# A rotation table spread by a matmul, one load for the projection weights, and three projections moved among the first scores

## The chip, the cores and the metric

The kernel runs on the 8 cores of one Trainium2 chip. Each core works on 4 of the 32 batches, with no exchange between cores; the weights and tables are the same tensors for all of them. The metric is device time in microseconds of the slowest core.

## The reference

One gated block of cross attention and a mixture of experts, in fp32:

```python
# x, c: (32, 64, 256) = batch, channel, time
q, k, v = split_heads(Wq @ layernorm(x) + bq), split_heads(Wk @ c + bk), split_heads(Wv @ c + bv)   # 8 heads of 8
q, k = rotary(q), rotary(k)            # t * cos(pos) + swap_halves(t) * sin(pos)
p = softmax(q @ k.T / sqrt(8))
x = x + tanh(g_xattn) * (Wo @ (p @ v) + bo)
y = sum over the top 2 of 8 experts of w_e * (W3[e] @ (silu(W1[e] @ n) * (W2[e] @ n)))   # n = layernorm(x)
x = x + tanh(g_ffn) * y
```

The layer norms go over the time axis of 256, and so the experts take a row of 256 times as their vector.

## The kernel before

A core has 4 batches of 64 channels, taken as 2 pairs of 128 partitions ("batch 0" and "batch 1" below are the pairs 0 and 1). Each pair has 16 heads, which go in 4 groups of 4 heads: 8 groups in all, numbered n = 0 to 7. For each group `stack_k(n)` and `stack_q(n)` gather the group's K and Q by selection matmuls, `copy_q` or `copy_kq` brings them to SBUF (`kqS`), and the four heads' K are put on separate partitions of `kM` (`mask_k`): for group 0 by ScalarE and VectorE out of PSUM, for the others by four small DMAs on SP. `score(n, h)` is then one head's scores (two matmuls), `row_max` on VectorE their negated row maxima, `add_max` adds these to Q's stack, `copy_qm` brings that to SBUF, and `score_t(n, h)` computes the scores again, transposed and with the maximum taken off, for the exponential on ScalarE. `weigh` is the product with V. Then come the output projection, the second layer norm, and the experts.

Every engine has one list of instructions, written out by hand, with semaphores between the lists; an engine takes its own list in order. To keep fp32 precision on the faster matmul type, K and Q are split in a rounded high part (`kq_hi`, ScalarE) and a low part (`kq_lo`, VectorE for batch 0, POOL for batch 1), each with its own selection matmul.

The start, to which the change belongs:

- SP (L236 to L240) loads batch 0's x and context (`xc`), `tab` (weights of K, the cosine and sine tables of 128 x 256 each, 5 columns of biases), `tab_q` (weights of Q), batch 1's `xc`, and `tab_l` (weights of V and of the output, gates), and then four pieces of the experts' weights. Behind these in its list stand the mask moves of the groups (L255).
- TensorE (L458 to L489) runs 11 warm-up matmuls on zeros (L283), waits for `tab`, projects batch 0's K, runs 3 warm-ups, projects batch 0's Q, batch 1's K (into the PSUM bank `aux`) and both batches' V (into `pv_bank`, L302), and then stacks group 0 and goes on to its scores. A projection has two halves (L288), as the rotation needs K and K with its halves swapped.
- VectorE does the layer norm of batch 0, waits for `tab`, and does `rotate()` (L736 to L745): per K and Q two products with the tables, out of PSUM and with the bias added, and a sum; then the two low parts. Then group 0's row maxima (L776).
- ScalarE sets ones in the three buffers of `kM` (`ones`, L632, four operations per buffer), builds the selection matrices (`select`, L640), rounds batch 0's K (L654) and Q (L658), copies batch 1's K out of PSUM with its bias (`copy_rope`, L565), and makes group 0's masks and copies.
- POOL clears buffers (`kM[:, 2]`, `sel_r`, and `vE` in `clear_v`), computes the inverse roots of the layer norms, and rotates batch 1.

`rope[0]` counts VectorE's steps of `rotate()`: 3 (`ROPE_K`) when the rotated K is there, 6 (`ROPE_Q`) when Q is, 7 when Q's low part is.

Of the kernel before, what the change touches and what calls it, by code (L numbers as in the profile page):

```python
# [17 lines left out]
F32 = mybir.dt.float32  # L18
F32R = mybir.dt.float32r
BF16 = mybir.dt.bfloat16  # L20
U32 = mybir.dt.uint32
ALU = mybir.AluOpType
ACT = mybir.ActivationFunctionType
AX = mybir.AxisListType
# [2 lines left out]
B_ALL, C, T = 32, 64, 256  # L27
B = B_ALL // CORES
HEADS, KCH = 8, 8
E, HID = 8, 176  # L30
P = 128
# [20 lines left out]
DEN = 2 * KCH  # L52


A_WK = 0
A_COS = A_WK + 2 * P
A_SIN, A_BIAS = A_COS + T, A_COS + 2 * T
A_ALL = A_BIAS + 5

Q_WQ = 0  # L60
Q_ALL = Q_WQ + 2 * P

L_WV = 0
L_IOTA = L_WV + P
# [2 lines left out]
L_ALL = L_GATES + 2  # L67
# [12 lines left out]
UP_ALL = up_at(UP_LOADS)  # L80


def rope_tables():
    inv = np.float32(1.0) / np.power(np.float32(10000.0), np.arange(0, KCH, 2, dtype=np.float32) / np.float32(KCH))
    f = np.arange(T, dtype=np.float32)[:, None] * inv.astype(np.float32)[None, :]
    f = np.concatenate([f, f], axis=-1)
    sign = np.where(np.arange(KCH) < KCH // 2, -1.0, 1.0).astype(np.float32)
    cos = np.tile(np.cos(f).T, (P // KCH, 1))
    sin = np.tile((np.sin(f) * sign).T, (P // KCH, 1))
    return np.concatenate([cos, sin], axis=1).astype(np.float32)  # L90


def build(nc, xc_in, table, table_q, late, w_up, w_down, out):
    xc_d = xc_in.rearrange("(n b) c t -> n (b c) t", b=2)
    o_d = out.rearrange("(n b) c t -> n (b c) t", b=2)
    with ExitStack() as stack:
        def sb(name, shape, dt=F32):
            return stack.enter_context(nc.sbuf_tensor(name, shape, dt))
# [4 lines left out]
        def sem(name):  # L103
            return stack.enter_context(nc.semaphore(name))
# [1 line left out]

        xc = sb("xc", [P, PAIRS, 2, T])
        xt, ct = xc[:, :, 0, :], xc[:, :, 1, :]
        tab, tab_q, tab_l = sb("tab", [P, A_ALL]), sb("tab_q", [P, Q_ALL]), sb("tab_l", [P, L_ALL])
        wkq = [tab[:, A_WK:A_WK + 2 * P], tab_q[:, Q_WQ:Q_WQ + 2 * P]]  # L110
        cosT, sinT = tab[:, A_COS:A_COS + T], tab[:, A_SIN:A_SIN + T]
        bias = [tab[:, A_BIAS + i:A_BIAS + i + 1] for i in range(5)]
        iota8 = tab_l[:, L_IOTA:L_IOTA + E]
        wo, gts, wv = tab_l[:, L_WO:L_WO + C + 1], tab_l[:, L_GATES:L_GATES + 2], tab_l[:, L_WV:L_WV + P]
        ident = sb("ident", [P, P])[:]
# [51 lines left out]

        x_in = [sem("x_in0"), sem("x_in1")]
        ident_made = sem("ident_made")
        tab_in, tab_q_in, late_in = sem("tab_in"), sem("tab_q_in"), sem("late_in")  # L170
        up_in = [sem(f"up_in{i}") for i in range(UP_LOADS)]
        dn_in = [sem(f"dn_in{i}") for i in range(DN_LOADS)]
        stored = sem("stored")
# [29 lines left out]
            sem("h_turned"), sem("hi_done"), sem("lo_done"), sem("down_done"), sem("out_ready"))  # L203


        WARM_START, WARM_X, WARM_K, WARM_Q = 11, 3, 1, 1
        UP_EARLY, GATE = 4, 12
        ROPE_K, ROPE_Q, ROPE_1 = 3, 6, 6

# [23 lines left out]

        @block.sync
        def _(sp):
            sp.dma_start(xc[:, 0].rearrange("p i t -> p (i t)"), xc_d[0]).then_inc(x_in[0], 16)  # L236
            sp.dma_start(tab[:], table).then_inc(tab_in, 16)
            sp.dma_start(tab_q[:], table_q).then_inc(tab_q_in, 16)
            sp.dma_start(xc[:, 1].rearrange("p i t -> p (i t)"), xc_d[1]).then_inc(x_in[1], 16)
            sp.dma_start(tab_l[:], late).then_inc(late_in, 16)  # L240

            def load_up(i):
                if i >= RAW:
                    sp.wait_ge(up_split, 1 + i - RAW)
                sp.dma_start(load_raw(i), up_piece(w_up, i)).then_inc(up_in[i], 16)

            def mask_k(n):

                sp.wait_ge(q_copied, n + 1)
                if n < KBUF:  # L250
                    sp.wait_ge(k_ones, GH * KBUF)
                if n >= KBUF:
                    sp.wait_ge(scored_t, 4 * (n - KBUF) + 4)
                for j in range(GH):
                    sp.dma_start(kM[kM_rows(j), n % KBUF, j, :].bitcast(F32), kqS[kM_rows(j), n % 2, 1, :].bitcast(F32)).then_inc(k_moved[n - 1][j], 16)  # L255

            def load_down(i):
                sp.wait_ge(up_split, 1 + UP_LOADS + i - RAW)
                sp.dma_start(load_raw(UP_LOADS + i), dn_piece(w_down, i)).then_inc(dn_in[i], 16)

            for i in range(UP_EARLY):
                load_up(i)
            mask_k(1)
            for n in range(2, GROUPS):
                mask_k(n)
                i = UP_EARLY + n - 2
                if i < UP_LOADS:
                    load_up(i)
                else:
                    load_down(i - UP_LOADS)  # L270
            for i in range(UP_EARLY + GROUPS - 2 - UP_LOADS, DN_LOADS):
                load_down(i)
            for p in range(PAIRS):
                sp.wait_ge(out_ready, p + 1)
                sp.dma_start(o_d[p], res[:, p, :]).then_inc(stored, 16)
            sp.wait_ge(stored, 16 * PAIRS)

        @block.tensor
        def _(pe):
            def warm(n, to=s_bank[0]):  # L280

                for _ in range(n):
                    pe.matmul(to[:], zeros_b[:, 0:P], zeros_b[:], start=True, stop=True)  # L283

            def project(i, r, src, to, done):


                pe.matmul(to[:, r * T:(r + 1) * T], wkq[i][:, r * P:(r + 1) * P], src, start=True, stop=True).then_inc(done, 1)  # L288

            def project_k(p, to):  # L290
                pe.wait_ge(x_in[p], 16)
                for r in range(2):
                    project(0, r, ct[:, p, :], to, k_proj)
# [5 lines left out]
            def project_v(p):  # L299
                pe.wait_ge(late_in, 16)  # L300
                for s in range(TC):
                    mm = pe.matmul(pv_bank[:, p * T + s * P:p * T + (s + 1) * P], ct[:, p, s * P:(s + 1) * P], wv,  # L302
                                   start=True, stop=True)
                mm.then_inc(v_proj, 1)
# [152 lines left out]

            pe.wait_ge(zeros_ready, 1)  # L458
            warm(WARM_START)
            pe.wait_ge(tab_in, 16)  # L460
            project_k(0, st_bank[0])
            warm(WARM_X)
            pe.wait_ge(tab_q_in, 16)
            for r in range(2):
                project_q(0, st_bank[1], r)
            project_k(1, aux)
            project_v(0)
            project_v(1)
            warm(WARM_K)
            stack_k(0)  # L470
            warm(WARM_Q)
            stack_q(0)
# [1 line left out]
            stack_q(1)  # L474
            score(0, 0)
            score(0, 1)
            pe.wait_ge(rope[0], 5)
            for b in range(2):
                mm = pe.matmul(st_bank[1][b * C:(b + 1) * C, 0:1], wo[:, 0:C], wo[:, C:C + 1], start=True, stop=True)
            mm.then_inc(bv_projected, 1)  # L480
            score(0, 2)
            score(0, 3)
            stack_k(2)
            stack_q(2)
            for r in range(2):
# [74 lines left out]
        def _(act):  # L560
# [68 lines left out]
            def ones(buf, done, j):  # L629
                act.wait_ge(*done)  # L630
                rows = slice(Q * j, Q * j + Q)
                nc.scalar.activation(kM[rows, buf, j, :], kM[rows, buf, (j + 1) % GH, :].bitcast(F32),  # L632
                                     ACT.Identity, bias=1.0).then_inc(k_ones, 1)
# [11 lines left out]
                ones(0, (k_zeroed, 1), j)  # L645
            for j in range(GH):
                ones(2, (k_zeroed2, 1), j)
            select(0, slice(0, 3, 2))
            select(1, slice(0, 4, 3))
            select(2, slice(1, 3))  # L650
            for j in range(GH):
                ones(1, (k_zeroed, 2), j)
            act.wait_ge(rope[0], ROPE_K)
            nc.scalar.activation(kq_hi[:, 0, 0, :], rot_a[:, 0, 0, :], ACT.Identity).then_inc(k_hi0, 1)  # L654
            act.wait_ge(late_in, 16)
            nc.scalar.activation(tg[:], gts[:], ACT.Tanh).then_inc(tanh_g, 1)
            act.wait_ge(rope[0], ROPE_Q)
            nc.scalar.activation(kq_hi[:, 0, 1, :], rot_a[:, 0, 1, :], ACT.Identity).then_inc(q_hi0, 1)  # L658
            copy_rope(0, 0)
            mask_k(0, 0)  # L660
            copy_q(0)
            mask_k(0, 1)
            mask_k(0, 2)
            copy_kq(1)
            copy_rope(0, 1)
            act.wait_ge(tanh_g, 1)
            nc.scalar.activation(tgh[:], tg[:, 1:2], ACT.Identity, scale=0.5).then_inc(tanh_g, 1)
            copy_kq(2)
# [49 lines left out]
        def _(dve):  # L718
# [166 lines left out]
            norm_moments(0)  # L885
            nc.vector.memset(kM[:, 1].bitcast(F32), 0.0).then_inc(k_zeroed, 1)
            norm_x(0)
            dve.wait_ge(tab_in, 16)
            rotate()
            mask_k(0, 3)  # L890
            nc.vector.tensor_copy(ident_r[:], ident).then_inc(ident_ready, 1)
# [74 lines left out]
        def _(pool):  # L966
# [52 lines left out]
                                        ALU.subtract).then_inc(dn_split, 1)  # L1019

            nc.gpsimd.memset(powers[:], -0.5).then_inc(pool_consts, 1)
            nc.gpsimd.memset(ident, 0.0).then_inc(ident_made, 1)
            pool.wait_ge(ident_made, 1)
            nc.gpsimd.affine_select(ident, ident, [[-1, P]], ALU.not_equal, 1.0, 0, 1).then_inc(ident_made, 1)
            nc.gpsimd.memset(sel_r[:].bitcast(F32), 0.0).then_inc(sel_zeroed, 1)
            nc.gpsimd.memset(kM[:, 2].bitcast(F32), 0.0).then_inc(k_zeroed2, 1)  # L1026
            clear_v(0)
            pool.wait_ge(pool_consts, 1)
            inverse_root(0, ln1, root1, mv, veps, rstd)
            pool.wait_ge(x_normed[0], 1)  # L1030
            clear_v(1)
            inverse_root(1, ln1, root1, mv, veps, rstd)
            norm_x(1)
# [90 lines left out]
```

## Time and profile before

| | us |
|---|---|
| three runs | 81.97, 83.18, 83.39 (median 83.18) |
| profiled execution | 81.5 |
| its span on the slowest core (core 3) | 79.7 |
| spans of the eight cores | 78.5 to 79.7 |
| TensorE busy | 72.0 (90% of the span) |
| VectorE, ScalarE, POOL busy | 56.9, 44.4, 46.1 |

The span goes from a core's first instruction to its last; the device time of the same execution has 1.8 us around it. A busy share is an average over stages with different limits: on core 3 TensorE is the busiest engine, but in the first microseconds it waits for loads and runs matmuls on zeros, which count as busy.

### The profile page before, as it was taken

Reading aid. Unit: us, or ns where it says so; the run is one execution under the profiler, and the core shown is the slowest. Engines: PE = TensorE matmul, PEld = TensorE weight load, DVE = VectorE, ACT = ScalarE, POOL = GpSimd, SP = SyncE. Lnnn points to the kernel's source line nnn. Section 1 sums busy time; section 2 is a strip of 40 time slices with the busy share of each in tenths; the row PEclk is TensorE's granted clock in tenths of the full one; section 3 lists DMA queues with packets and bytes.
Section 4 is the critical chain, followed back from the end, with each engine's and each line's share of the span. In section 5 each row is a group of like instructions: output and inputs, shape, how many; then the busy total and the mean of one; then the engine's idle time right before and its main releaser. Section 6 shows DMA issues by size and latency. Waiting matters only on the chain.

```text
span 79.7 us, 1659 instructions; the slowest of 8 cores (78.5 to 79.7 us)
## 1 busy us (share of the span) xinstructions
PE 72.0 (90%) x544; PEld 58.3 (73%) x544; DVE 56.9 (71%) x140; ACT 44.4 (56%) x96; POOL 46.1 (58%) x58
## 2 busy tenths in 40 slices
PE   4976997987899999999899999999989999999960
PEld 1324895866878787786666469876979999999950
DVE  4462988967594849794999764879998888297520
ACT  6989559387987867687656592702233312243200
POOL 6986007969999999999996452009599600000000
PEclk9999999999999999999999999999999999999999
DMA  0958980010342535251607900000000000001001
GB/s 0 277 110 305 295 284 35 12 37 25 61 177 49 185 51 184 53 183 30 203 25 223 319 0 12 0 0 0 0 0 0 8 0 0 0 0 66 0 0 66
DMA packets 3751, 6.53 MB, mean 82 GB/s; under 512 B 640, under 2 KB 1824, under 8 KB 3744
## 3 DMA queue, kind: packets, MB, share of 16 engines
q1 hardware_dynamic: 3744, 6.44, 27.5%
q8 instruction: 4, 0.07, 0.3%
q14 instruction: 3, 0.02, 0.1%
HBM read 5.49 MB, written 0.26 MB: 72 GB/s over the span
## 4 chain that ended last, share of the span: by engine, by line
PE 66%; DVE 13%; DMA 11%; issue 4%; ACT 2%; SPq 0%; DVEq 0%
PE pv_bank L384 9%; PE s_bank L346 9%; PE st_bank L370 8%; PE s_bank L406 8%; DMA tab<-in_table_dram 7%; PE stk_bank L406 6%; PE aux L453 5%; PE pv_bank L453 5%; DMA kM<-kqS 4%; DVE mpl L776 4%; PE st_bank L288 4%; PE st_bank L443 2%; DVE h L866 2%; PE stk_bank L356 2%; DVE oT L785 2%
## 5 line engine op out<-in xcount | busy, mean ns | idle before, releaser
L776 DVE TENSOR_REDUCE mpl<-s_bank 128x2 fp32r<-128x512 f32 x32 | 20.9, 685 | 6.9 <-PE s_bank L346 6.4
L599 ACT ACTIVATE probs<-st_bank 128x512 f32<-128x512 f32 x32 | 18.6, 597 | 6.8 <-PE st_bank L370 6.0
L346 PE MATMUL s_bank<-kM,kqS 128*128 128x256 f32 x64 | 13.9, 302 | 1.3 <-DVE mpl L776 0.8
L1009 POOL TENSOR_TENSOR wup_lo<-w_raw,wup_hi 128x704 fp32r<-128x704 f32 (+1 forms) x8 | 13.6, 1704 | 0.7
L370 PE MATMUL st_bank<-qM,kM 128*128 128x256 f32 x64 | 13.4, 291 | 0.5 <-ACT qM L593 0.5
L346 PEld LDWEIGHTS s_bank<-kM,kqS 128*128 128x128 f32 x64 | 9.8, 189 | 2.6 <-issue 2.1
L370 PEld LDWEIGHTS st_bank<-qM,kM 128*128 128x128 f32 x64 | 9.9, 189 | 1.8 <-ACT qM L593 1.0
L384 PE MATMUL pv_bank<-probs,vE 128*32 128x256 f32 x128 | 8.6, 385 | 0.0
L1018 POOL TENSOR_TENSOR wdn_lo<-w_raw,wdn_hi 128x704 fp32r<-128x704 f32 x4 | 6.8, 1698 | 1.8 <-DVE oT L792 1.5
L624 ACT ACTIVATE hT_hi<-st_bank 128x512 fp32r<-128x512 f32 (+1 forms) x6 | 3.4, 562 | 7.0 <-PE st_bank L443 6.9
L283 PE MATMUL s_bank<-zeros_b 128*128 128x512 bf16 x16 | 5.9, 513 | 1.2 <-DVE zeros_b L881 1.2
L1005 POOL TENSOR_SCALAR wup_hi<-w_raw 128x704 fp32r<-128x704 f32 (+1 forms) x8 | 6.3, 787 | 0.1
L1014 POOL TENSOR_SCALAR wdn_hi<-w_raw 128x704 fp32r<-128x704 f32 x4 | 3.1, 779 | 5.4 <-DVE oT L792 5.3
L384 PEld LDWEIGHTS pv_bank<-probs,vE 128*32 128x32 f32 x128 | 3.3, 109 | 2.5 <-ACT probs L599 0.2
L632 ACT ACTIVATE kM<-kM 32x256 fp32r<-32x256 f32 x12 | 5.0, 413 | 0.4 <-POOL kM L1026 0.2
L617 ACT ACTIVATE rot_a<-s_bank 128x352 f32<-128x352 f32 x4 | 1.8, 462 | 5.5 <-PE s_bank L406 5.5
L283 PEld LDWEIGHTS s_bank<-zeros_b 128*128 128x128 bf16 x16 | 1.9, 127 | 3.9 <-issue 2.4
L874 DVE TENSOR_TENSOR hT_lo<-st_bank,hT_hi 128x512 fp32r<-128x512 f32 (+1 forms) x6 | 3.8, 639 | 1.2 <-ACT hT_hi L624 1.2
L969 POOL TENSOR_SCALAR veps<-mv 128x1 f32<-128x1 f32 x4 | 0.9, 224 | 6.5 <-DVE mv L725 4.3
L406 PE MATMUL s_bank<-wup_hi,xT_hi 128*128 128x352 f32 (+1 forms) x16 | 4.2, 342 | 0.0
L406 PE MATMUL stk_bank<-wup_hi,xT_hi 128*128 128x352 f32 x16 | 4.2, 341 | 0.0
L406 PE MATMUL s_bank<-wup_hi,xT_lo 128*128 128x352 f32 (+1 forms) x16 | 3.9, 324 | 0.0
(142 smaller groups left out, 169.0 us busy)
## 6 DMA issues: line engine op xcount, KB each, us to landing
w_raw<-in_w_up_dram SPq DMA_DIRECT2D x6, 352.0 KB, 3.8
w_raw<-in_w_down_dram SPq DMA_DIRECT2D x4, 352.0 KB, 4.2
w_raw<-in_w_up_dram SPq DMA_DIRECT2D x2, 356.0 KB, 7.6
kM<-kqS SPq DMA_DIRECT2D x28, 24.0 KB
xc<-in_xc_dram SPq DMA_DIRECT2D x2, 256.0 KB, 4.8
tab<-in_table_dram SPq DMA_DIRECT2D x1, 386.5 KB, 5.4
out_dram<-res SPq DMA_DIRECT2D x2, 128.0 KB, 1.7
tab_q<-in_table_q_dram SPq DMA_DIRECT2D x1, 128.0 KB, 5.6
```

The lines of the kernel that those rows point to most:

```text
L283: pe.matmul(to[:], zeros_b[:, 0:P], zeros_b[:], start=True, stop=True)
L346: mm = pe.matmul(s_bank[h % 2][:, t * T:(t + 1) * T], kqS[:, n % 2, 0, t * P:(t + 1) * P], kM[:, n % KBUF, h, :], start=True, stop=True)
L370: mm = pe.matmul(st_bank[h % 2][:, s * T:(s + 1) * T], kM[:, n % KBUF, h, s * P:(s + 1) * P], qM[:, n % 2, :], start=True, stop=True)
L384: mm = pe.matmul(pv_bank[Q * j:Q * j + Q, 0:T], vE[:, p, s, e, b * GH + j, :], probs[:, n % 2, j, s, :], start=(e == 0 and s == 0), stop=( ...
L406: mm = pe.matmul(to, a[i](k), b[j](k), start=(first and n == 0 and k == 0), stop=(last and n == 2 and k == KD - 1))
L453: mm = pe.matmul(y_bank[p][:, 0:T], a[:, j % HBUF, i * P:(i + 1) * P], w[:, b0 + i, :], start=(b0 + i == 0 and m == 0), stop=(b0 + i == FC ...
L599: nc.scalar.activation(probs[:, n % 2, h, :, :].rearrange("p s t -> p (s t)"), st_bank[h % 2][:], ACT.Exp, scale=SCALE).then_inc(exp_done, 1)
L632: nc.scalar.activation(kM[rows, buf, j, :], kM[rows, buf, (j + 1) % GH, :].bitcast(F32), ACT.Identity, bias=1.0).then_inc(k_ones, 1)
L776: nc.vector.tensor_reduce(mpl[:, n % 2, :, Q * h + MROW:Q * h + MROW + 1].rearrange("p t o -> p (t o)"), s_bank[h % 2][:].rearrange("p (t ...
L1005: nc.gpsimd.tensor_scalar(up_piece(wup_hi, i), load_raw(i), 1.0, 0.0, ALU.mult, ALU.add).then_inc(up_rounded, 1)
L1009: nc.gpsimd.tensor_tensor(up_piece(wup_lo, i), load_raw(i), up_piece(wup_hi, i).bitcast(F32), ALU.subtract).then_inc(up_split, 1)
L1018: nc.gpsimd.tensor_tensor(dn_piece(wdn_lo, i), load_raw(UP_LOADS + i), dn_piece(wdn_hi, i).bitcast(F32), ALU.subtract).then_inc(dn_split, 1)
```

## The change

The cosine and sine tables are no longer loaded as 128 rows of fp32. Their 8 different rows come as three bf16 terms each (24 rows), beside a 24 x 128 matrix of zeros and ones, and one bf16 matmul spreads and adds them into the bank `aux`, from which ScalarE copies them to `rot_t`. The weights of K and Q and the biases come in one load, `wp`. TensorE's list has 6 warm-ups, the spreading matmul, 2 warm-ups, batch 0's K, 1 warm-up, Q, and 8 warm-ups; batch 1's key projection and the two V projections go between group 0's scores. ScalarE's and POOL's lists are put in another order: `ones(1)` goes behind the rounding of batch 0's K, `copy_rope(0, 0)` and the tanh of the gates behind group 1's copy, POOL clears `kM[:, 2]` first and `vE` later.

```diff
+TERMS = 3
+S_SEL = 0
+S_ROT = S_SEL + P
+S_ALL = S_ROT + 2 * T
+W_BIAS = 4 * P
+W_ALL = W_BIAS + 5
...
+        rot24, wp, tab_l = sb("rot24", [TERMS * KCH, S_ALL], U16), sb("wp", [P, W_ALL]), sb("tab_l", [P, L_ALL])
+        rot_t = sb("rot_t", [P, 2, T])
+        cosT, sinT = rot_t[:, 0, :], rot_t[:, 1, :]
...
-        WARM_START, WARM_X, WARM_K, WARM_Q = 11, 3, 1, 1
+        WARM_START, WARM_R, WARM_X, WARM_Y, WARM_Q = 6, 2, 1, 8, 1
...
         @block.sync
+            sp.dma_start(rot24[:], rotation).then_inc(rot_in, 16)
             sp.dma_start(xc[:, 0].rearrange("p i t -> p (i t)"), xc_d[0]).then_inc(x_in[0], 16)
-            sp.dma_start(tab[:], table).then_inc(tab_in, 16)
-            sp.dma_start(tab_q[:], table_q).then_inc(tab_q_in, 16)
+            sp.dma_start(wp[:], w_proj).then_inc(wp_in, 16)
             sp.dma_start(xc[:, 1].rearrange("p i t -> p (i t)"), xc_d[1]).then_inc(x_in[1], 16)
...
             warm(WARM_START)
-            pe.wait_ge(tab_in, 16)
+            pe.wait_ge(rot_in, 16)
+            pe.matmul(aux[:], rot24[:, S_SEL:S_SEL + P].bitcast(BF16), rot24[:, S_ROT:S_ROT + 2 * T].bitcast(BF16), start=True, stop=True).then_inc(rot_spread, 1)
+            warm(WARM_R)
+            pe.wait_ge(wp_in, 16)
             project_k(0, st_bank[0])
             warm(WARM_X)
-            pe.wait_ge(tab_q_in, 16)
             for r in range(2):
                 project_q(0, st_bank[1], r)
-            project_k(1, aux)
-            project_v(0)
-            project_v(1)
-            warm(WARM_K)
+            warm(WARM_Y)
             stack_k(0)
...
             score(0, 0)
             score(0, 1)
+            pe.wait_ge(rot_copied, 2)
+            project_k(1, aux)
+            pe.wait_ge(late_in, 16)
             pe.wait_ge(rope[0], 5)
...
             score(0, 2)
+            project_v(0)
             score(0, 3)
+            project_v(1)
             stack_k(2)
...
+            act.wait_ge(rot_spread, 1)
+            for r in range(2):
+                nc.scalar.activation(rot_t[:, r, :], aux[:, r * T:(r + 1) * T], ACT.Identity).then_inc(rot_copied, 1)
             select(0, slice(0, 3, 2))
             select(1, slice(0, 4, 3))
             select(2, slice(1, 3))
+            act.wait_ge(rope[0], ROPE_K)
+            nc.scalar.activation(kq_hi[:, 0, 0, :], rot_a[:, 0, 0, :], ACT.Identity).then_inc(k_hi0, 1)
             for j in range(GH):
                 ones(1, (k_zeroed, 2), j)
-            act.wait_ge(rope[0], ROPE_K)
-            nc.scalar.activation(kq_hi[:, 0, 0, :], rot_a[:, 0, 0, :], ACT.Identity).then_inc(k_hi0, 1)
-            act.wait_ge(late_in, 16)
-            nc.scalar.activation(tg[:], gts[:], ACT.Tanh).then_inc(tanh_g, 1)
             act.wait_ge(rope[0], ROPE_Q)
             nc.scalar.activation(kq_hi[:, 0, 1, :], rot_a[:, 0, 1, :], ACT.Identity).then_inc(q_hi0, 1)
-            copy_rope(0, 0)
             mask_k(0, 0)
...
             copy_kq(1)
+            copy_rope(0, 0)
             copy_rope(0, 1)
+            act.wait_ge(late_in, 16)
+            nc.scalar.activation(tg[:], gts[:], ACT.Tanh).then_inc(tanh_g, 1)
...
-            dve.wait_ge(tab_in, 16)
+            dve.wait_ge(rot_copied, 2)
             rotate()
...
             nc.gpsimd.memset(powers[:], -0.5).then_inc(pool_consts, 1)
+            nc.gpsimd.memset(kM[:, 2].bitcast(F32), 0.0).then_inc(k_zeroed2, 1)
             nc.gpsimd.memset(ident, 0.0).then_inc(ident_made, 1)
...
             nc.gpsimd.memset(sel_r[:].bitcast(F32), 0.0).then_inc(sel_zeroed, 1)
-            nc.gpsimd.memset(kM[:, 2].bitcast(F32), 0.0).then_inc(k_zeroed2, 1)
-            clear_v(0)
             pool.wait_ge(pool_consts, 1)
             inverse_root(0, ln1, root1, mv, veps, rstd)
             pool.wait_ge(x_normed[0], 1)
+            clear_v(0)
+            pool.wait_ge(rope[0], ROPE_K)
             clear_v(1)
             inverse_root(1, ln1, root1, mv, veps, rstd)
```

## Rows read from the trace of the kernel before

**Rows 1.** Spans of the cores: first to last instruction, mean granted TensorE clock
```profile
core 0: 78.5 us, clock 1.000
...
core 3: 79.7 us, clock 1.000
```

**Rows 2.** Chain of waits, core 3: start us, length us, what
```profile
1.16 5.41 DMA tab<-in_table_dram
...
6.61 1.13 PE st_bank L288 x4
...
9.25 0.86 PE aux L288 x4
10.12 0.89 PE pv_bank L302 x8
...
13.96 0.47 PE s_bank L346 x2
...
14.56 0.48 PE s_bank L346 x2
...
15.51 0.88 PE st_bank L288 x4
...
17.58 0.50 PE st_bank L370 x2
```

**Rows 3.** Timeline, core 3, 0 to 16 us: start, length, engine, line, operation
```profile
1.18 4.31 PE L283 MATMUL s_bank<-zeros_b 128*128 128x512 bf16 x11 [1.18 <-DVE zeros_b L881]
...
1.62 0.43 SPq L238 DMA_DIRECT2D tab_q<-in_table_q_dram  x1
...
3.77 0.43 DVE L721 BATCH_NORM_STATS2 stats<-xc 128x6 f32<-128x256 f32 x1 [1.03 <-DMA xc<-in_xc_dram]
...
4.17 1.73 ACT L632 ACTIVATE kM<-kM 32x256 fp32r<-32x256 f32 x4 [0.21 <-POOL kM L1026]
...
6.85 1.71 ACT L632 ACTIVATE kM<-kM 32x256 fp32r<-32x256 f32 x4
...
7.86 0.48 DVE L736 SCALAR_TENSOR_TENSOR rot_a<-st_bank,tab 128x256 f32<-128x256 f32 x1 [1.19 <-PE st_bank L288]
...
9.23 0.42 ACT L654 ACTIVATE kq_hi<-rot_a 128x256 fp32r<-128x256 f32 x1 [0.66 <-DVE rot_a L741]
...
10.54 0.99 DVE L745 TENSOR_TENSOR kq_lo<-rot_a,kq_hi 128x256 fp32r<-128x256 f32 x2
10.66 0.42 ACT L658 ACTIVATE kq_hi<-rot_a 128x256 fp32r<-128x256 f32 x1 [0.92 <-DVE rot_a L741]
...
10.98 0.46 ACT L565 ACTIVATE rot_a<-aux,tab 128x256 f32<-128x256 f32 x1
...
12.54 0.81 PE L346 MATMUL s_bank<-kM,kqS 128*128 128x256 f32 x4
...
13.12 2.64 DVE L776 TENSOR_REDUCE mpl<-s_bank 128x2 fp32r<-128x512 f32 x4 [0.32 <-PE s_bank L346]
...
13.28 0.20 PEld L479 LDWEIGHTS st_bank<-tab_l 128*64 128x64 f32 x4
```

**Rows 4.** Timeline, core 0, 0 to 14 us
```profile
1.18 4.09 PE L283 MATMUL s_bank<-zeros_b 128*128 128x512 bf16 x11 [1.18 <-DVE zeros_b L881]
...
6.59 0.48 DVE L736 SCALAR_TENSOR_TENSOR rot_a<-st_bank,tab 128x256 f32<-128x256 f32 x1
...
11.43 0.81 PE L346 MATMUL s_bank<-kM,kqS 128*128 128x256 f32 x4
```

**Rows 5.** Page, DMA issues: KB each, median us from issue to landing
```profile
xc<-in_xc_dram SPq DMA_DIRECT2D x2, 256.0 KB, 4.8
tab<-in_table_dram SPq DMA_DIRECT2D x1, 386.5 KB, 5.4
```

**Rows 6.** Timeline, core 2, 0 to 14 us
```profile
1.18 4.87 PE L283 MATMUL s_bank<-zeros_b 128*128 128x512 bf16 x11 [1.18 <-DVE zeros_b L881]
...
5.84 1.55 PE L288 MATMUL st_bank<-xc,tab 128*128 128x256 f32 x4
```

More of the change, by code:

```diff
@@ L20 @@
 BF16 = mybir.dt.bfloat16
-U32 = mybir.dt.uint32
+U32, U16 = mybir.dt.uint32, mybir.dt.uint16
 ALU = mybir.AluOpType
@@ L52 @@
 DEN = 2 * KCH
[L55 to L61, printed above, removed]
+TERMS = 3
[4 more added lines that the diff above has]
+W_ALL = W_BIAS + 5
 L_WV = 0
@@ L80, with rotation_rows @@
 UP_ALL = up_at(UP_LOADS)
-def rope_tables():
+def rotation_rows():
     inv = np.float32(1.0) / np.power(np.float32(10000.0), np.arange(0, KCH, 2, dtype=np.float32) / np.float32(KCH))
@@ L87, in rope_tables, with build @@
     sign = np.where(np.arange(KCH) < KCH // 2, -1.0, 1.0).astype(np.float32)
[L88 to L93, printed above, removed]
+    spread = np.tile(np.eye(KCH), (1, P // KCH))
+    rows = np.concatenate([np.cos(f).T, (np.sin(f) * sign).T], axis=1).astype(np.float32)
+    terms = []
+    for _ in range(TERMS):
+        upper = (rows.view(np.uint32) & np.uint32(0xFFFF0000)).view(np.float32)
+        terms.append(np.concatenate([spread.astype(np.float32), upper], axis=1))
+        rows = rows - upper
+    return (np.concatenate(terms, axis=0).view(np.uint32) >> 16).astype(np.uint16)
+def build(nc, xc_in, rotation, w_proj, late, w_up, w_down, out):
     xc_d = xc_in.rearrange("(n b) c t -> n (b c) t", b=2)
@@ L108, in build @@
         xt, ct = xc[:, :, 0, :], xc[:, :, 1, :]
[L109 to L112, printed above, removed]
+        rot24, wp, tab_l = sb("rot24", [TERMS * KCH, S_ALL], U16), sb("wp", [P, W_ALL]), sb("tab_l", [P, L_ALL])
+        rot_t = sb("rot_t", [P, 2, T])
+        cosT, sinT = rot_t[:, 0, :], rot_t[:, 1, :]
+        bias = [wp[:, W_BIAS + i:W_BIAS + i + 1] for i in range(5)]
         iota8 = tab_l[:, L_IOTA:L_IOTA + E]
@@ L169, in build @@
         ident_made = sem("ident_made")
-        tab_in, tab_q_in, late_in = sem("tab_in"), sem("tab_q_in"), sem("late_in")
+        rot_in, wp_in, late_in = sem("rot_in"), sem("wp_in"), sem("late_in")
+        rot_spread, rot_copied = sem("rot_spread"), sem("rot_copied")
         up_in = [sem(f"up_in{i}") for i in range(UP_LOADS)]
@@ L285, in project @@
             def project(i, r, src, to, done):
-                pe.matmul(to[:, r * T:(r + 1) * T], wkq[i][:, r * P:(r + 1) * P], src, start=True, stop=True).then_inc(done, 1)
+                pe.matmul(to[:, r * T:(r + 1) * T], wp[:, (2 * i + r) * P:(2 * i + r + 1) * P], src, start=True, stop=True).then_inc(done, 1)
             def project_k(p, to):
@@ L1088 @@
     iota = _np.broadcast_to(_np.arange(E, dtype=_np.float32)[None, :], (P, E))
-    table = _np.concatenate([w_proj[:, 0], w_proj[:, 1], rope_tables(), biases], axis=1)
-    table_q = _np.concatenate([w_proj[:, 2], w_proj[:, 3]], axis=1)
     late = _np.concatenate([w_proj[:, 4], iota, w_o, gates], axis=1)
+    w_proj = _np.concatenate([w_proj[:, 0:4].reshape(P, 4 * P), biases], axis=1)
     ups = [a["L0_ffn_W" + n].reshape(E * HID, KD, P) for n in "12"]
@@ L1102 @@
     xc = _np.concatenate([a["x"], a["ctx_2048"]], axis=2)
-    given = {"xc": xc, "table": table, "table_q": table_q, "late": late, "w_up": w_up, "w_down": w_down}
+    given = {"xc": xc, "rotation": rotation_rows(), "w_proj": w_proj, "late": late, "w_up": w_up, "w_down": w_down}
     nc = _bacc.Bacc("TRN2", target_bir_lowering=False, num_devices=CORES)
```

## The prediction, made before the changed kernel was run

> **What bounds the kernel now.** I read the spans of the cores first. All cores do the same work, yet core 3 takes 79.7 us and core 0 78.5 [rows 1]. The time is that of the slowest core, so I stay with core 3 and ask where it lost 1.2 us.
>
> The chain of waits answers that for the start [rows 2]. On core 3 the first long piece is the load of `tab`, issued at 1.16 and landed at 6.57; batch 0's key projection starts at 6.61. Behind it the chain goes through TensorE: batch 1's key projection from 9.25, the V projections from 10.12, group 0's scores up to the first transposed score at 17.58.
>
> The timeline of the same stretch shows what the chain, which names one releaser at a time, hides [rows 3]. VectorE takes the projection over at 7.86 (`rotate`, first product), ScalarE rounds the rotated K at 9.23 and the rotated Q at 10.66, and VectorE ends the second low part at 10.54 + 0.99 = 11.53; the low half of Q's stacking matmul can only follow that. So two chains run side by side up to the first score at 12.54: TensorE's, and the rotation on VectorE and ScalarE. The rotation is the one that counts: whatever stands ahead of it on TensorE, `stack_q` waits for 11.53. Call the start of the first product R. On core 3 R was 7.86, the rounding of Q began at R + 2.80 and the first score at R + 4.68.
>
> Does a late start reach the end? Core 0 had R = 6.59 and its first score at 11.43 [rows 4], 1.11 ahead of core 3; its span is 1.2 shorter [rows 1]. So a shift at the first score goes through to the end in full, and I use a factor of 1.
>
> **The change, part by part.**
>
> *Loads.* Ahead of the first projection went `xc` (256 KB) and `tab` (386.5 KB) [rows 5]. Now it is `rot24` (24 rows of 1,280 bytes, 30 KB), `xc`, and `wp`, 128 rows of 517 words = 258.5 KB, which holds Q's weights too. One issue takes the queue 0.43 [rows 3], so `xc` lands at 3.77 + 0.43 = 4.20 (VectorE's first statistics start as it lands, at 3.77 [rows 3]). From there `tab` took 6.57 - 3.77 = 2.80 for its 386.5 KB; at that rate 258.5 KB take 1.87, and `wp` lands at 6.07. The bounds: without the 0.43, 5.64; if the time from issue to landing stays 5.41 whatever the bytes, 1.62 + 5.41 = 7.03. I take 6.07, as the rate is that of the same load at the same place. Then the projection starts at 6.11 and R = 6.11 + 1.25 = 7.36, **0.50 earlier** (0.93 earlier to 0.46 later).
>
> *The table.* A load as small as `rot24` has no row; `xc`, eight times its size, landed some 3 us after its issue, so about 3.8 is a late bound. Its one bf16 matmul is bounded by the warm-ups of the same 512 columns: eleven took 4.09 to 4.87 [rows 4, 6], some 0.4 each. Both are over before ScalarE is free. ScalarE first does eight `ones`; the second four start 0.21 earlier, as POOL clears their buffer sooner, and end at 4.17 + 1.73 - 0.21 = 5.69. Then it copies the table out of PSUM, two copies of 0.46 each by the row of `copy_rope` [rows 3], to 6.61. VectorE waits for that, but at R = 7.36 it has been there for 0.75. If that cover goes (an early `wp`), it is a floor: R can't be below 6.65.
>
> *ScalarE's order.* The four `ones(1)`, 1.71 together, ran from 6.85 to 8.56, under the wait for the projection [rows 3]. They now stand behind the rounding of K, and that waits for the rotation: it starts at R + 1.37 (9.23 - 7.86) and takes 0.42. So the rounding of Q gets its turn at R + 1.37 + 0.42 + 1.71 = R + 3.50, while VectorE has Q ready at R + 2.80. The rounding of Q, the second low part, `stack_q`, `copy_q` and the first score are queued behind it: **0.70 later** (0.6 if operations overlap a little; 0 only if R came so late that another wait covers it). ScalarE's other moves, `copy_rope(0, 0)` (0.46) and the tanh, go behind the first masks: batch 1's rotation and the fourth row maximum's end want them, both later.
>
> So the first score comes at 12.54 - 0.50 + 0.70 = 12.74: the `ones` eat the earlier load.
>
> *The projections.* Batch 1's K (0.86) and both V (0.89) [rows 2] leave the stretch before the first score. Eight warm-ups take their place there, which changes nothing, as the rotation sets that stretch. The three come in among group 0's scores: 0.86 before the third score, 0.45 before and 0.44 after the fourth. TensorE's idle time there is small: the second score ends at 12.54 + 0.81 = 13.35, the four weight loads of the bias matmul at 13.28 + 0.20 = 13.48 [rows 3], the third score runs from 13.96 to 14.43, the fourth from 14.56, and from there to 16.39, the end of batch 1's Q projection, there is no gap [rows 2]. That is 0.48 + 0.13 = 0.61 of idle time for 1.75 of work: **1.14 later** at the end of that projection. Behind it ScalarE's two copies and `copy_qm` lead to the first transposed score, and all of that moves along. The bounds: 1.75 if the gaps can't be used, and nothing if VectorE's row maxima set this stretch. Those four take 2.64 back to back from 13.12 [rows 3], to 15.76, but TensorE runs on to 16.39 without a wait; so I stay near the middle, 0.9 to 1.3.
>
> *What is late next.* SP's first four mask moves wait for `copy_kq(1)` and go with the first score, the next four with `copy_kq(2)`, 1.3 later, like TensorE that reads them. POOL rotates batch 1 behind `copy_rope`, later by as much; its reader, the fifth `stack_k`, is later by the same. POOL's `clear_v` moves are hidden by the time until V is copied in group 1. The layer norm's root on POOL comes earlier, since `clear_v(0)` is behind it; nobody gains, as TensorE waits for `wp` then. I cost these at nothing; each would cost its lateness if its reader did not move too.
>
> **Sum.** -0.50 + 0.70 + 1.14 = +1.34 us. On the profiled execution, 81.5 us with a span of 79.7, that gives 82.8 and 81.0. The profiled one is quicker than all three runs shown (81.97 to 83.39), so I put the difference on their median: 83.18 + 1.34 = 84.5.
>
> **Rivals.**
>
> *The clock.* TensorE starts at the lower of its levels. Eleven 512-column warm-ups from 1.18 on take 4.09 on core 0, 4.31 on core 3 and 4.87 on core 2 [rows 3, 4, 6]: on core 2 all at 1.2 GHz, on cores 0 and 3 the last ones at 2.4, which the granted clock of the span doesn't show (1.000 for cores 0 and 3 [rows 1]). On core 2 even the key projection took 1.55 and not 1.13 [rows 2, 6]. Before the rise TensorE had run without a pause since 1.18. Now it has nine matmuls, to about 1.18 + 9 x 0.43 = 5.05, and then stands until `wp`. A core that has not risen by then may project at 1.2 GHz: 0.86 more for K, so R 0.7 to 0.86 later, with Q's share in the shadow of the `ones`. Sum: +2.0 to +2.2, up to +2.5 if stacking is slow too; 85.3. For it: cores rise at different times, and one late core of eight is enough. Against it: the pause is 1.1, as core 3's was before (5.49 to 6.61), which its projection did not feel. The Trainium skill's "TensorE: Matmul & The Clock Gate", section "What's actually happening", says that the throttled state is the default, that activity releases it, and that the moment of release varies because the monitor does not start with the kernel; cores 0 and 2 agree that it varies. By that page fewer warm-ups are a risk, and it speaks for this rival. Chance 0.25.
>
> *The load is no earlier.* If landing goes by the time from the issue, or by eight cores reading one table, R stays or slips by up to 0.46: 0 + 0.70 + 1.14 = +1.84, up to +2.3; 85.2. Against it: the bytes up to the weights fall from 642.5 to 544.5 KB. Chance 0.12.
>
> *The projections are hidden.* If TensorE's gaps in group 0 are wider than I read, because row maxima or mask copies set the pace, the 1.14 goes and -0.50 + 0.70 = +0.20 stays: 83.4. With R at its floor too (1.21 earlier) it would be -0.51: 82.7. It decides from 1.1 of idle time; the rows show 0.61. Chance 0.15. The floor alone gives -1.21 + 0.70 + 1.14 = +0.63, so a gain of over 2% (1.66 us) needs two of my terms to be wrong.
>
> **How the numbers follow.** Forecast 0.48, its own range +0.6 to +1.8: 83.8 to 85.0. The clock 0.25, late load 0.12, hidden 0.15. 2% of 83.18 is 1.66 us, about what a measurement of this kernel can tell from no change. Slower by over that: most of the clock case (0.22), most of the late load (0.08), a tenth of the forecast (0.05) = 0.35. Faster by over 2%: 0.04. Within: 0.61. The range goes from 82.6 (hidden, floor) to 85.7 (clock, with stacking slow).
>
> **What the changed profile would show.** Right: `wp` landed near 6.1 on core 3's kind; the first product near 7.4; `ones` on 32 partitions between the two roundings on ScalarE, and VectorE's second low part waiting for ScalarE; the first score near 12.7; the first transposed score near 18.9, and TensorE busy through group 0's scores. Wrong: a first score before 12.0, idle time left in group 0, warm-level projections turned into ones of twice the length, or an end that does not move with the first transposed score.

## The result, and the profile after

| | before | changed |
|---|---|---|
| median on the same chips, us | 82.58 (4 runs) | 84.2 (4 runs) |
| profiled execution, us | 81.5 | 83.2 |
| its span on the slowest core, us | 79.7 (core 3) | 81.4 (core 5) |
| spans of the cores, us | 78.5 to 79.7 | 79.5 to 81.4 |

The ratio is 1.0153, with a 95% interval of 1.0094 to 1.0212; it is of undisturbed runs alone, while the medians take in all runs. On 82.58 that is +1.26 us. It is slower; the interval reaches past 2%.

The spans of the cores (first to last instruction, mean granted clock), the answer to [rows 1]:

```profile
core 0: 79.6 us, clock 1.000
...
core 5: 81.4 us, clock 1.000
...
core 7: 81.1 us, clock 1.000
```

Six cores need 79.5 to 80.0, and two stand out. The chain of waits of core 5, its first 20 us (start, length, what), against [rows 2]:

```profile
1.62 5.16 DMA wp<-in_w_proj_dram
...
6.82 1.15 PE st_bank L294 x4
...
8.07 0.48 DVE rot_a L749
...
9.44 0.42 ACT kq_hi L665
9.85 0.30 ACT kM L642
...
11.06 0.41 ACT kM L642
...
11.49 0.42 ACT kq_hi L669
...
11.94 0.43 DVE kq_lo L758
...
12.42 0.39 PE stk_bank L337
...
13.38 0.81 PE s_bank L352 x4
14.19 0.86 PE aux L294 x4
...
15.26 0.43 PE s_bank L352 x2
15.69 0.44 PE pv_bank L308 x4
16.14 0.24 PE s_bank L352 x2
16.37 0.44 PE pv_bank L308 x4
...
17.30 0.88 PE st_bank L294 x4
...
19.37 0.50 PE st_bank L376 x2
```

Three things are to be seen. The chain still starts with the weights' load, landed at 6.78. From 9.85 to 11.47 it runs through ScalarE's `ones` (kM, L642), which was on no chain before. And from 13.38 to 18.18 TensorE has no pause: the moved projections (aux, pv_bank) stand one behind the other with the scores.

I split a core's start as in the prediction: R (VectorE's first product), from R to the first score, and from there to the first transposed score. The rest, to the end of the span, is 61.8 to 62.3 on every core before and 61.8 to 62.1 after.

| us | before, core 3 | before, all cores | changed, core 5 | changed, all cores |
|---|---|---|---|---|
| R | 7.86 | 6.59 to 7.92, mean 7.33 | 8.07 | 6.42 to 8.07, mean 6.94 |
| R to first score | 4.68 | 4.68 to 4.84 | 5.31 | 5.30 to 5.47 |
| first score to first transposed | 5.04 | 5.02 to 5.04 | 5.99 | 5.98 to 6.01 |

Core 5 against core 3: +0.21 + 0.63 + 0.95 = +1.79, which the tail brings to the 1.7 of the spans.

The timeline of core 5, as [rows 3]:

```profile
5.73 0.66 ACT L660 ACTIVATE rot_t<-aux 128x256 f32<-128x256 f32 x2
...
9.76 1.71 ACT L642 ACTIVATE kM<-kM 32x256 fp32r<-32x256 f32 x4
...
11.49 0.42 ACT L669 ACTIVATE kq_hi<-rot_a 128x256 fp32r<-128x256 f32 x1
...
11.94 0.42 DVE L758 TENSOR_TENSOR kq_lo<-rot_a,kq_hi 128x256 fp32r<-128x256 f32 x1 [0.96 <-ACT kq_hi L669]
```

The rounding of Q starts 3.42 after R, as soon as the `ones` are done, and VectorE stands 0.96 until it is. The table is in place at 6.39, long before R.

Core 7, the second slowest, shows another thing (timeline, against [rows 6]):

```profile
4.39 1.03 PE L289 MATMUL s_bank<-zeros_b 128*128 128x512 bf16 x2
...
5.59 2.08 PE L294 MATMUL st_bank<-xc,wp 128*128 128x256 f32 x4 [0.17 <-DMA wp<-in_w_proj_dram]
...
7.78 0.48 DVE L749 SCALAR_TENSOR_TENSOR rot_a<-st_bank,wp,rot_t 128x256 f32<-128x256 f32 x1 [1.15 <-PE st_bank L294]
7.88 1.91 PE L294 MATMUL st_bank<-xn,wp 128*128 128x256 f32 x4
```

Its weights were there at 5.55, but the key projection took 2.08 and not 1.13, and Q's 1.91 and not 1.03: about twice as long, as at the lower of TensorE's two clock levels, 1.2 in place of 2.4 GHz. The granted clock of this stretch reads 1.00, so it is the lengths that show it; the warm-up between the two projections, on zeros, took 0.63 and not 0.38 as well. I call that a cold core; its R is 7.78, where core 3, with a load as late but warm, has 6.89. TensorE had stood for 0.17 here, and none of its warm-ups had run faster. Core 5 stood much longer, 1.60, and was warm; its last two warm-ups had already sped up (0.83 and not 1.03):

```profile
4.39 0.83 PE L289 MATMUL s_bank<-zeros_b 128*128 128x512 bf16 x2
```

Core 0, an early one (timeline):

```profile
6.54 0.48 DVE L749 SCALAR_TENSOR_TENSOR rot_a<-st_bank,wp,rot_t 128x256 f32<-128x256 f32 x1 [0.21 <-PE st_bank L294]
...
11.85 0.82 PE L352 MATMUL s_bank<-kM,kqS 128*128 128x256 f32 x4
```

The load of `wp` on core 0 and on core 5 (DMA issues: KB, us from issue to landing):

```profile
wp<-in_w_proj_dram SPq DMA_DIRECT2D x1, 258.5 KB, 3.3
...
wp<-in_w_proj_dram SPq DMA_DIRECT2D x1, 258.5 KB, 5.2
```

So the same load lands 3.2 to 5.2 us after its issue, on one chip, in one execution. On the early cores R is 6.42 to 6.6: core 2 (6.43) waited there for ScalarE's copies of the table, core 0 (6.54) for its projection.

### The profile page after: what moved, and what is told of

Its sections match the earlier page's. It is cut to its first block, busy times and chain, and to the rows that moved or that the text cites. A ratio compares the mean times of both kernels' runs of the same rounds, so it can differ in the third digit from the quotient of the medians.

```text
span 81.4 us, 1668 instructions; the slowest of 8 cores (79.5 to 81.4 us)
## 1 busy us (share of the span) xinstructions
PE 73.1 (90%) x547; PEld 58.0 (71%) x547; DVE 56.7 (70%) x140; ACT 45.2 (56%) x98; POOL 46.2 (57%) x58
## 4 chain that ended last, share of the span: by engine, by line
PE 69%; DVE 12%; DMA 6%; ACT 5%; issue 3%; SPq 1%; DVEq 0%
PE s_bank L352 10%; PE pv_bank L390 10%; PE st_bank L376 9%; PE s_bank L412 7%; DMA wp<-in_w_proj_dram 6%; PE stk_bank L412 6%; PE aux L459 5%; PE pv_bank L459 5%; PE st_bank L294 2%; PE st_bank L449 2%; PE stk_bank L362 2%; DVE h L879 2%; DVE mpl L789 2%; PE stk_bank L337 2%; ACT kM L642 2%
## 5 line engine op out<-in xcount | busy, mean ns | idle before, releaser
L642 ACT ACTIVATE kM<-kM 32x256 fp32r<-32x256 f32 x12 | 4.9, 412 | 0.3
L412 PE MATMUL s_bank<-wup_lo,xT_hi 128*128 128x352 f32 (+1 forms) x16 | 3.9, 323 | 0.0
## 6 DMA issues: line engine op xcount, KB each, us to landing
wp<-in_w_proj_dram SPq DMA_DIRECT2D x1, 258.5 KB, 5.2
```

The costliest lines, as they stand in the source:

```text
L412: mm = pe.matmul(to, a[i](k), b[j](k), start=(first and n == 0 and k == 0), stop=(last and n == 2 and k == KD - 1))
```

## Experiments

Theory: three terms add up, R, the `ones` (0.6) and the moved projections (0.95). Rivals: the clock (cold cores), the load alone, and room for the projections among the scores. Times go against the kernel before on the same chip; R and the rest are read from each profile's timelines, core by core.

**The projections, alone.** The kernel before with only the move, and with it ScalarE's copy of batch 1's K behind group 1's copy, as in the change (not shown):

```diff
-            project_k(1, aux)
-            project_v(0)
-            project_v(1)
-            warm(WARM_K)
+            warm(8)
...
+            project_k(1, aux)
+            pe.wait_ge(late_in, 16)
...
             score(0, 2)
+            project_v(0)
             score(0, 3)
+            project_v(1)
```

> The kernel before with only the three projections moved among group 0's scores (eight warm-ups in their place, copy_rope of batch 1's K behind group 1's copy). Theory: +0.95 us, a ratio of 1.0115; the first score stays 4.68 after R, the first transposed one comes 6.0 after the first score. Rival (hidden among the scores): 1.000.

Ratio 1.018 (0.999 to 1.037). The interval is wide, the rows are not: on all eight cores the first transposed score comes 5.98 to 6.00 after the first score, and that 4.62 to 4.69 after R. Its core 6 (timeline):

```profile
8.19 0.48 DVE L737 SCALAR_TENSOR_TENSOR rot_a<-st_bank,tab 128x256 f32<-128x256 f32 x1 [1.52 <-PE st_bank L288]
...
12.88 0.81 PE L346 MATMUL s_bank<-kM,kqS 128*128 128x256 f32 x4
...
18.86 0.51 PE L370 MATMUL st_bank<-qM,kM 128*128 128x256 f32 x2 [0.51 <-ACT qM L594]
```

From 12.88 to 18.86 are 5.98. The rival "hidden" falls: 0.95 of the 1.75 is paid. The slowest core of this profile is another, core 5 (81.1 us), though its R is early, 6.98: at 37.94 its scores wait 1.28 for a mask move, issued at 33.40 and landed at 37.89.

```profile
37.94 0.50 PE L346 MATMUL s_bank<-kM,kqS 128*128 128x256 f32 x2 [1.28 <-DMA kM<-kqS]
```

So the term is shown by the rows, and the time, whose interval takes in 1, doesn't show it by itself.

**The ones, alone.** The kernel before with only ScalarE's order of the change:

```diff
-            for j in range(GH):
-                ones(1, (k_zeroed, 2), j)
             act.wait_ge(rope[0], ROPE_K)
             nc.scalar.activation(kq_hi[:, 0, 0, :], rot_a[:, 0, 0, :], ACT.Identity).then_inc(k_hi0, 1)
+            for j in range(GH):
+                ones(1, (k_zeroed, 2), j)
```

> The kernel before with one thing changed: ScalarE's ones(1) behind the rounding of batch 0's K. Order theory: on every core the rounding of Q starts 3.42 after R in place of 2.80 and the first score 5.31 after R in place of 4.68; +0.63 us, a ratio of 1.0075. Rival (the cover is still there): 1.000 and 4.68.

Ratio 1.000 (0.992 to 1.008): the time decides nothing. The rows do (core 2, timeline):

```profile
8.34 0.48 DVE L736 SCALAR_TENSOR_TENSOR rot_a<-st_bank,tab 128x256 f32<-128x256 f32 x1 [1.67 <-PE st_bank L288]
...
10.03 1.71 ACT L632 ACTIVATE kM<-kM 32x256 fp32r<-32x256 f32 x4
...
11.88 0.40 ACT L658 ACTIVATE kq_hi<-rot_a 128x256 fp32r<-128x256 f32 x1
...
13.75 0.81 PE L346 MATMUL s_bank<-kM,kqS 128*128 128x256 f32 x4
```

The rounding of Q starts 3.54 after R, and the first score comes 5.40 to 5.41 after R on all cores, 0.72 later than before. Of this some 0.1 is the tanh's, which stands there too: without it, in the change, Q is rounded 3.43 after R.

**Taking the parts out of the changed kernel.** First the `ones` back ahead, then the projections back (the reverse of the diffs above), then both:

> The changed kernel with ScalarE's four ones(1) put back ahead of the rounding of batch 0's K. Order theory: the ones behind the rounding hold up the rounding of Q (R + 3.42 in the changed kernel against R + 2.80 before), so Q is rounded at R + 2.8 again, the first score comes 4.68 after R and not 5.31, and the kernel is 0.6 us quicker than the changed one: a ratio of about 1.008 to the kernel before, where the changed one had 1.015. Load theory (the loss is one core's late load or late clock and the order costs nothing): 1.015 again.

> The changed kernel with batch 1's K projection and both V projections back ahead of group 0's stacking, in place of the eight warm-ups. Theory: the first transposed score comes 5.03 after the first score and not 6.0, so 0.95 us quicker than the changed kernel: a ratio of about 1.004. Rival (TensorE has room among group 0's scores and the loss lies ahead of the first score): 1.015 again. The first score itself should stay 5.31 after R.

> The changed kernel with both undone: ones(1) ahead of the rounding of K, the three projections ahead of group 0's stacking. What is left are the loads, the spread table, and POOL's order. Order theory: 0.6 + 0.95 us quicker than the changed kernel, 0.3 quicker than before if R is 0.4 earlier as in the mean over the cores: a ratio of 0.996. If one core's late load decides, as in the changed kernel's profile (R 0.15 later on the latest core): 1.002. Load theory: 1.01 or more.

Ratios: `ones` ahead 1.018 (1.011 to 1.026), no gain; projections back 1.014 (1.006 to 1.022), much less than expected; both 1.006 (1.000 to 1.012), not below 1. As the terms were in the rows of all three (5.03 from first to first transposed score with the projections back), something else set the slowest core. The one with the `ones` ahead, core 5, timeline:

```profile
7.04 2.08 PE L294 MATMUL st_bank<-xc,wp 128*128 128x256 f32 x4 [1.62 <-DMA wp<-in_w_proj_dram]
...
9.23 0.48 DVE L749 SCALAR_TENSOR_TENSOR rot_a<-st_bank,wp,rot_t 128x256 f32<-128x256 f32 x1 [2.64 <-PE st_bank L294]
9.34 1.91 PE L294 MATMUL st_bank<-xn,wp 128*128 128x256 f32 x4
...
11.29 0.48 DVE L749 SCALAR_TENSOR_TENSOR rot_a<-st_bank,wp,rot_t 128x256 f32<-128x256 f32 x1 [0.72 <-PE st_bank L294]
...
12.66 0.42 ACT L669 ACTIVATE kq_hi<-rot_a 128x256 fp32r<-128x256 f32 x1 [1.64 <-DVE rot_a L754]
```

A cold core with a late load: R is 0.94 later by the projection, and Q's products wait 0.72 for the slow Q projection, so that Q is rounded 3.43 after R although nothing stands ahead of it on ScalarE. On a cold core the `ones` are covered again, which fits that putting them back showed nothing in the time; this was the longest execution of its six (84.92 us, the others 82.91 to 83.9), so for those it is argued and not shown. In these three kernels 11 of 24 cores were cold, among them the slowest of each.

**The change again.**

> The changed kernel once more, beside its variants on one chip: 1.010 to 1.020 again by the sum of +1.26 us. Clock theory: in its profile some cores, those where TensorE had stood still before `wp` landed, project batch 0's K in 2.08 us and not in 1.13, and the slowest core is one of these or the one with the latest `wp`.

Ratio 1.025 (1.016 to 1.034), a little over what I expected, with two cold cores; the slowest, core 6 with 82.7, was cold with `wp` at 6.9. So the clock's rival is real, and part of the spread from run to run.

**Keeping TensorE busy.** More warm-ups behind the spreading matmul: two more (eleven matmuls of 512 columns ahead of the key projection, as before) in the changed kernel and in the one with both parts undone, and four more (thirteen, the diff) in the latter:

```diff
-        WARM_START, WARM_R, WARM_X, WARM_Y, WARM_Q = 6, 2, 1, 8, 1
+        WARM_START, WARM_R, WARM_X, WARM_Y, WARM_Q = 6, 6, 1, 8, 1
```

> The changed kernel with WARM_R = 6 - 2 = 4, so eleven 512-column matmuls before batch 0's key projection, as the kernel before had. Clock theory: no core projects K in 2.08 us any more; the cores that did lose 0.9 us in R and some 0.6 to 1.3 behind it, as Q's projection is slow too, so the slowest core gains up to 1.5 us: a ratio of 1.005 to 1.010 where the changed kernel has 1.015 to 1.018. Rival (the latest load sets the slowest core whatever the clock): no change, 1.015.

> The loads and the spread table alone (ones(1) ahead, projections ahead of the stacking), and eleven matmuls before the key projection. By the terms: no cold projection, the first score 4.68 to 4.96 after R, 5.03 from there to the first transposed score. What is left is R of the slowest core: if its `wp` lands as late as `tab` did (6.6 to 6.8), a ratio of 1.000; if it lands 0.5 earlier on that core too, 0.994. Without the clock's part it would stay at e3's 1.006.

> e7 with the same two more warm-ups and `xc` ahead of `wp` as in the change. With e7 and e9 it tells the warm-ups from the order of the loads. Clock theory: 0.995 where e7 has 1.000; load theory: as e7.

With eleven in the changed kernel the medians were 84.53 and, of the kernel before, 83.81, without a ratio: the time settles nothing. The expectation that no core would be cold failed, with two cold cores here and one in the version with both parts undone, whose ratio is 1.000 (0.994 to 1.006). With thirteen **0.9958 (0.9942 to 0.9973)**, the one version that beats the kernel before, by 0.3 us. Its latest core, core 1 (timeline):

```profile
4.39 1.98 PE L289 MATMUL s_bank<-zeros_b 128*128 128x512 bf16 x6
...
6.87 1.13 PE L294 MATMUL st_bank<-xc,wp 128*128 128x256 f32 x4 [0.50 <-DMA wp<-in_w_proj_dram]
...
8.12 0.48 DVE L748 SCALAR_TENSOR_TENSOR rot_a<-st_bank,wp,rot_t 128x256 f32<-128x256 f32 x1 [1.40 <-PE st_bank L294]
...
9.37 0.48 DVE L748 SCALAR_TENSOR_TENSOR rot_a<-st_bank,wp,rot_t 128x256 f32<-128x256 f32 x1
...
12.62 0.81 PE L352 MATMUL s_bank<-kM,kqS 128*128 128x256 f32 x4
...
17.65 0.51 PE L376 MATMUL st_bank<-qM,kM 128*128 128x256 f32 x2 [0.30 <-ACT qM L602]
```

4.50 from R to the first score, 0.18 less than before, and 5.03 from there as before. The 0.18 is Q's projection, which has one warm-up ahead of it and not three: VectorE takes up Q 1.25 after R here (9.37), where on core 3 of the kernel before it was 1.43:

```profile
9.29 0.48 DVE L736 SCALAR_TENSOR_TENSOR rot_a<-st_bank,tab 128x256 f32<-128x256 f32 x1
```

R is 8.12, no earlier than the latest before (7.92). The cold cores, counted over all profiles (key projection over 2.0):

| 512-column matmuls ahead of the key projection | kernels | cold cores |
|---|---|---|
| nine | the change (two profiles) and its three variants | 14 of 40 |
| eleven, `tab` loads | before and its two variants | 1 of 24 |
| eleven, `wp` load | three variants | 3 of 24 |
| thirteen | three variants | 0 of 24 |

What TensorE did before tells more than the count. In the five profiles with nine matmuls the warm-ups ran slow to their end (5.41 or 5.42) on 20 cores. On 15 of these TensorE then stood for the load, and 14 were cold; on the other five it went straight on and sped up within the projection (1.22 to 1.67). Seven cores whose warm-ups had already sped up stood for 0.3 to 1.6, and none was cold. A core can also fall back: core 1 of the changed kernel with eleven had sped up, stood for 1.91 and then took 1.65 for K's projection and 1.91 for Q's, the length of a cold core's; from 9 to 11 us its granted clock reads 0.50. It was the slowest core of that profile.

**The ones without cold cores.** The last version with only the `ones` behind again:

> e10 with one thing changed: ones(1) behind the rounding of batch 0's K again, as in the change. In e10's late cores the first score comes 4.49 after R. Order theory, undisturbed by cold projections now: 5.31 after R on every core, the slowest core 0.8 us later than in e10: a ratio of 1.004 to 1.006 where e10 has 0.996. Rival (as the times of e1 and e5 seem to say, the ones cost nothing): 0.996 again.

Ratio 1.0084 (1.0047 to 1.0121), against 0.9958 without, each to the kernel before on its own chip: 1.3%, or 1.0 us, where I expected 0.8 to 1.0% and the rows give 0.81 (core 1, timeline; 5.30 to 5.32 after R on all cores):

```profile
7.68 0.48 DVE L748 SCALAR_TENSOR_TENSOR rot_a<-st_bank,wp,rot_t 128x256 f32<-128x256 f32 x1
...
11.11 0.42 ACT L668 ACTIVATE kq_hi<-rot_a 128x256 fp32r<-128x256 f32 x1
12.98 0.81 PE L352 MATMUL s_bank<-kM,kqS 128*128 128x256 f32 x4
```

The two intervals don't meet, so the term is in the time too; the load theory, by which the order costs nothing, falls.

**The order of the loads.** `wp` ahead of `xc`, with eleven and with thirteen matmuls:

```diff
             sp.dma_start(rot24[:], rotation).then_inc(rot_in, 16)
+            sp.dma_start(wp[:], w_proj).then_inc(wp_in, 16)
             sp.dma_start(xc[:, 0].rearrange("p i t -> p (i t)"), xc_d[0]).then_inc(x_in[0], 16)
-            sp.dma_start(wp[:], w_proj).then_inc(wp_in, 16)
```

> e7 with `wp` issued ahead of batch 0's `xc`. In the profiles so far `xc` lands within 0.4 us of the same time on all cores, while `wp` lands 3.0 to 5.7 after its issue. If the spread is that of the shared weights and not of their place in the queue, `wp` lands 0.46 earlier on the late cores too (its issue is one place earlier), and the slowest core gains up to 0.46 us: a ratio of 0.995. If the bytes ahead set it, it gains more, up to 1 us; and if both loads end together whatever the order, nothing: 1.000.

> e8 with two more warm-ups (thirteen matmuls of 512 columns ahead of the key projection, to 6.7 us if all are slow). Clock theory: no pause ahead of the projection, so no key projection of 2.07 us; the slowest core is 0.9 to 1.5 us quicker in executions where a cold core was the slowest: a ratio of 0.990. Rival (which level a core has at 6 to 7 us does not hang on two more warm-ups): as e8.

1.000 (0.997 to 1.003) and 1.001 (0.997 to 1.005); I had expected 0.990 for thirteen by the clock, and no core was cold in either profile. `wp` lands by 4.7 on every core now, but `xc` takes over its lateness (core 6, eleven matmuls, timeline):

```profile
6.64 0.43 DVE L733 BATCH_NORM_STATS2 stats<-xc 128x6 f32<-128x256 f32 x1 [3.90 <-DMA xc<-in_xc_dram]
6.75 1.10 PE L294 MATMUL st_bank<-xc,wp 128*128 128x256 f32 x4 [0.68 <-DMA xc<-in_xc_dram]
```

So the late landing belongs to the second large load, whichever it is, and not to the weights that all cores share. A late `xc` costs more than a late `wp`: R comes 2.08 after it here (8.70 after 6.62) and 1.29 after a late `wp`, as the layer norm stands ahead of the rotation in VectorE's list.

## Why the prediction was right, and where it was not

The time, 84.2, and the ratio, +1.26 us on 82.58, are what was forecast (+1.34, within 2%). Its terms held unequally.

- *The projections*, +1.14: +0.95, shown in the rows of the change and of the move alone. TensorE had 0.80 of room where I read 0.61; the change's chain shows the 1.74 of work without a pause between. No run has the moved projections without either cold cores or a late mask move beside them, so their price in the time is not shown by itself.
- *ScalarE's order*, +0.70: +0.63. The rounding of Q comes 3.42 after R and not 3.50, as the first of the `ones` starts 0.10 before K's rounding ends; I had named that as the 0.6. The 0.72 alone in the kernel before holds the tanh's 0.1. In the variants with thirteen matmuls the same order costs 0.81, as Q is ready 0.18 earlier there, behind one warm-up instead of three. That gain I had not seen, as I had taken VectorE alone to set the distance from R to the rounding of Q; in the change the `ones` hide it.
- *The load*, "R 0.50 earlier": this step failed. I forecast the landing of `wp` at 6.07 by `tab`'s rate on core 3. No core had that: seven of eight had it at 4.8 to 5.6, with R at 6.4 to 6.9 but for the cold core 7; the eighth at 6.8, and the slowest core sets the time. Over the nine profiles with `wp` behind `xc` the mean landing is 5.6, before and in its two variants 5.8, but the latest core's is 6.4 to 7.3 (mean 6.8) against 6.6 to 7.2 (mean 6.9). The mean over the cores gained 0.2, the latest next to nothing. The term that was mis-sized is what fewer bytes save: 0.93 by my rate, while from issue to landing the latest core saved 0.5 (5.2 against 5.7 in the mean), which the issue, 0.46 later behind `rot24`, takes back. I had costed one core's load as if each core had a time of its own, fixed by bytes. The rival "the load is no earlier" was right for the core that counts, and its sum of +1.84 is close to what the two slowest cores show (+1.79).
- *The clock*, a rival at 0.25: it came true on one and on two cores in the two profiles of the change, on cores that had not sped up before the pause, as I named it, and dearer than priced (R 0.94 later on a cold core, 0.7 to 0.86 forecast). In the first of these profiles a cold core was the second slowest, in the second the slowest. The page of the Trainium skill, "TensorE: Matmul & The Clock Gate", section "What's actually happening", says that activity releases the clock, and at a moment that varies. The trace agrees: in one execution the two warm-ups ahead of the projection took 0.60 on core 4, 0.83 on core 5 and 1.03 on core 7.
- *The sum*: +1.34 forecast; +1.79 between the slowest cores of the pair of profiles, +1.26 in the times. Against the profiles the load's term was 0.71 too good, and the two others together 0.26 too dear. That the time came out so near is in part luck: R of the latest core varies by more than that from one execution to the next (8.07 and 9.15 in the two profiles of the change).
- *The floor and the factor of 1*: the table was there at 6.39 (6.61 forecast), and the tail from the first transposed score on is 62 us, within 0.3 on 104 of the 112 cores profiled. So a factor of 1 held, with exceptions that matter: with the projections alone moved, and with the `ones` behind and thirteen matmuls, the slowest core was one with a longer tail (63.5 and 62.6), where a mask move came late.

What stays open: why the second of the two large loads is late by 1 to 2 us on some cores, changing from execution to execution. The traces hold a pattern: before and in its two variants one core of each neighbouring pair (0 and 1, 2 and 3, and so on) has `tab` at 6.15 to 7.15 and the other at 4.66 to 5.42, in all 12 pairs. With `wp` second, 20 landings in nine profiles came at 6.0 or later, and only once were both cores of a pair among them. That points at something that the two cores of a pair share; no kernel here tried it.

## What to carry to other kernels

A gain on a load counts only on the core where it lands last: compare the latest core before and after, over several executions, not the mean. Before work is moved under another engine's "idle" time, count that engine's gaps in the stretch, in us: here there was room for 0.80 of 1.75. And an operation that is hidden under a wait must stay ahead of what ends that wait; behind it, in an in-order list, it is on the path with its full length.

## What the runs showed of the hardware

- The same 258.5 KB load, issued at the same time on eight cores, took 3.2 to 5.2 us to land; the lateness went to `xc` when `xc` came second, and fell on one core of a pair, seldom on both.
- With nine matmuls ahead of the projection in place of eleven, and TensorE standing until the load landed, it projected at half speed on a third of the cores (14 of 40, against 4 of 48). The price was 0.94 in R and, with the `ones` ahead, up to 1.6 more to the first score (6.06 after R on the costliest cold core, 4.50 on the late warm core of the version with thirteen). The granted clock showed 1.000 for the cold core 7 as well, and 0.50 on a core that had sped up and fallen back.
